# One key load a head, maxima by masked copies, and the output turned inside the last head of an attention

## What was changed

- **Keys:** Wk's columns are reordered on the host to (feature, head), `k_parts_d` has one copy of a part for each of the six terms, written by six DMAs, each as soon as its part is done, and a head's keys come by one DMA of 96 rows.
- **Maxima:** `max_row` copies all 12 rows into the query tile of query head h, times a mask that keeps three of them and zeroes nine. Four such copies of ScalarE a head stand behind the exponentials of steps 4, 5 and 6 (two). `m_rows`, the 32 small DMAs and GpSimd's three memsets are gone. TensorE's first scores of a head wait for all four copies.
- **Order of SyncE:** what stood behind `load_maxima` moves up, the expert's weights among it.
- **First exponentials:** `exps(0, 0)` and `exps(0, 1)` go ahead of `split_hi(0, 7)` and `split_hi(0, 8)`.
- **Output:** in the last head three of the four chunks of the output are turned in steps 1, 3 and 5; products with Wo of the first tiles go between the last turn of pv and the last chunk.
- **Experts:** `strengths` goes one quarter earlier, and `logits` is done in two halves, before the third and the fourth quarter.

```diff
 def load_keys(sp, early, kv):
     slot = kv % RING
-    for i, (_, kj) in enumerate(TERMS):
-        sp.dma_start(early.k_st[slot][AD * i:AD * (i + 1)], early.k_parts_d[kj, kv * AD:(kv + 1) * AD]
-                     ).then_inc(early.st_in[slot], 16)
+    sp.dma_start(early.k_st[slot][0:ROWS], early.k_parts_d[:, :, kv].rearrange("i d t -> (i d) t")
+                 ).then_inc(early.st_in[slot], 16)
...
-            sp.wait_ge(early.k_part3, NB)
-            sp.dma_start(early.k_parts_d.rearrange("j p t -> p j t"), early.k_parts[:]).then_inc(early.k_out, 16)
+            for part, done in enumerate((early.k_part1, early.k_part2, early.k_part3)):
+                sp.wait_ge(done, NB)
+                for i, (_, kj) in enumerate(TERMS):
+                    if kj == part:
+                        sp.dma_start(early.k_parts_d[i].rearrange("d v t -> (d v) t"), early.k_parts[:, part, :]
+                                     ).then_inc(early.k_out, 16)
...
             silu(0, 2, hid[:, 0, :], hid[:, 1, :])
+            exps(0, 0)
+            exps(0, 1)
             split_hi(0, 7)
             split_hi(0, 8)
-            exps(0, 0)
-            exps(0, 1)
...
                 sp.wait_ge(sc_ready, 8 * (kv - RING + 1))
                 load_keys(sp, early, kv)
                 load_queries(kv)
-                load_maxima(kv - 1)
                 load_expert(kv - RING)
...
-            def max_rows(kv):
+            def max_row(kv, s, h):
                 act.wait_ge(mT_ready, kv + 1)
                 rows = slice(ROWS, ROWS + MROWS)
-                nc.scalar.copy(m_rows[rows, :], odd_ps[rows, :]).then_inc(m_row_done, 1)
+                nc.scalar.activation(q_st[s][rows, h, :], odd_ps[rows, :], ACT.Copy, scale=head_mask[rows, h:h + 1]
+                                     ).then_inc(m_row_done, 1)
...
                 for n in range(2, 8):
                     exps(kv, n)
-                    if n == 4 and more:
-                        max_rows(kv + 1)
+                    for h in {4: (0,), 5: (1,), 6: (2, 3)}.get(n, ()) if more else ():
+                        max_row(kv + 1, (s + 1) % RING, h)
...
+            def turned(k):
                 dve.wait_ge(aT_ready, k + 1)
-                nc.vector.tensor_copy(attnT[:, k, :], banks[k]).then_inc(aT_done, 1)
+                nc.vector.tensor_copy(attnT[:, k, :], banks[k % 2]).then_inc(aT_done, 1)
+
+            for k in range(KD - 1):
+                turned(k)
+            normalise(KVH - 1)
+            turned(KD - 1)
...
                 if n == 0:
-                    pe.wait_ge(max_in, REP * 16 * (kv + 1))
+                    pe.wait_ge(m_row_done, REP * kv + REP)
...
+            for n in range(8):
+                values(KVH - 1, 1, n)
+                if n < 6:
+                    scores(KVH - 1, 1, n + 2)
+                if n in (1, 3, 5):
+                    turn_chunk((n - 1) // 2)
             pe.wait_ge(wo_in, 16)
+            out_product(0, 0)
+            turn_pv(KVH - 1)
+            out_product(0, 1)
+            out_product(0, 2)
+            turn_chunk(KD - 1)
+            for k in range(KD - 1):
+                out_product(1, k)
+            out_product(0, KD - 1)
+            out_product(1, KD - 1)
+            for t in range(2, TT):
                 for k in range(KD):
+                    out_product(t, k)
...
-                    if e == 0 and f == 2:
+                    if e == 0 and f == 1:
                         strengths()
-                    if e == 0 and f == 3:
-                        logits()
+                    if e == 0 and f >= 2:
+                        logits(f - 2)
```

More of the change, by code:

```diff
@@ L326, in _ @@
             for name, dst in (("wk", early.wk), ("ctxT", early.ctxT), ("wv", early.wv), ("wq", early.wq),
-                              ("ident_b", early.ident_b[:])):
+                              ("ident_b", early.ident_b[:]), ("head_mask", early.head_mask[:])):
                 sp.dma_start(dst, A[name]).then_inc(early.loaded, 16)
@@ L1043, in keys @@
             def keys(b):
-                pe.wait_ge(early.loaded, 5 * 16)
+                pe.wait_ge(early.loaded, 6 * 16)
                 if b == 0:
@@ L1101, in attention_ffn_block @@
                  sc_ps[1][:, 0, :], sc_ps[1][:, 1, :], pv_ps[:], odd_ps[:]]
-        ident, ident_b = early.ident, early.ident_b
+        ident, ident_b, head_mask = early.ident, early.ident_b, early.head_mask
         ctxT, wq = early.ctxT, early.wq
@@ L1162, in attention_ffn_block @@
         wo_in = sem("wo_in"); expert_in = [sem(f"expert_in{i}") for i in range(2 * NE)]; small_in = sem("small_in")
[L1163 removed]
+        q_out = [sem(f"q_out{i}") for i in range(2)]; out_done = sem("out_done2")
         xT_ready = sem("xT_ready"); xT_even = sem("xT_even"); xT_odd = sem("xT_odd")
@@ L1189, in _ @@
             sp.wait_ge(early.ones_set, RING)
-            sp.wait_ge(early.k_out, 16)
+            sp.wait_ge(early.k_out, 16 * len(TERMS))
             load_keys(sp, early, 0)
@@ L1206, in load_queries @@
                                  q_parts_d[kv, 0:run].rearrange("j d h t -> (j d) h t")).then_inc(st_in[s], 16)
-            def load_maxima(kv):
-                s = kv % RING
-                sp.wait_ge(m_row_done, kv + 1)
-                for h in range(REP):
-                    rows = slice(ROWS + 3 * h, ROWS + 3 * h + 3)
-                    sp.dma_start(q_st[s][rows, h, :], m_rows[rows, :]).then_inc(max_in, 16)
             for part, done in enumerate((part1_done, part2_done, part3_done)):
@@ L1269, in _ @@
             pool.wait_ge(halves_set, 1)
-            for s in range(RING):
-                nc.gpsimd.memset(q_st[s][ROWS:P], 0.0).then_inc(zero_set, 1)
-            pool.wait_ge(zero_set, RING)
             pool.wait_ge(early.v_done, 3)
@@ L1355, in _ @@
             nc.scalar.copy(lead[:, 5:6], minus_half[:, 0:1]).then_inc(pv_done, 1)
-            max_rows(0)
+            act.wait_ge(early.loaded, 6 * 16)
+            for h in range(REP):
+                max_row(0, 0, h)
             def head(kv, s, more=True):
@@ L1450, in _ @@
             head(KVH - 2, 0, True, False)
-            head(KVH - 1, 1, False, False)
-            for k in range(KD):
+            def turned(k):
                 dve.wait_ge(aT_ready, k + 1)
-                nc.vector.tensor_copy(attnT[:, k, :], banks[k]).then_inc(aT_done, 1)
+                nc.vector.tensor_copy(attnT[:, k, :], banks[k % 2]).then_inc(aT_done, 1)
[3 more added lines that the diff above has]
+            turned(KD - 1)
             def statistics(n, t):
@@ L1656, in _, with turn_chunk, out_product @@
             head(KVH - 2, 0, 3, True, False)
-            head(KVH - 1, 1, 3, False, False)
-            pe.wait_ge(attn_done, KVH + 1)
-            turn(attn, aT_ready, 0)
-            pe.wait_ge(wo_in, 16)
-            pe.wait_ge(aT_done, KD)
-            for t in range(TT):
+            def turn_chunk(k):
+                pe.wait_ge(attn_done, 2 * k + 3)
+                if k < 2:
+                    pe.wait_ge(smax_done, 16 * KVH + 2)
+                else:
+                    pe.wait_ge(aT_done, k - 1)
+                for t in range(TT):
+                    ins = nc.tensor.transpose(banks[k % 2][:, t * P:(t + 1) * P], attn[:, t, k * P:(k + 1) * P], ident[:])
+                ins.then_inc(aT_ready, 1)
+            def out_product(t, k):
+                pe.wait_ge(aT_done, k + 1)
+                ins = nc.tensor.matmul(banks[2 + t], attnT[:, k, t * P:(t + 1) * P], wo[:, k, :],
+                                       start=k == 0, stop=k == KD - 1)
+                if k == KD - 1:
+                    ins.then_inc(o_ready, 1)
+            for n in range(8):
[4 more added lines that the diff above has]
+                    turn_chunk((n - 1) // 2)
+            pe.wait_ge(wo_in, 16)
+            out_product(0, 0)
[8 more added lines that the diff above has]
+            for t in range(2, TT):
                 for k in range(KD):
-                    ins = nc.tensor.matmul(banks[4 + t], attnT[:, k, t * P:(t + 1) * P], wo[:, k, :],
-                                           start=k == 0, stop=k == KD - 1)
-                ins.then_inc(o_ready, 1)
+                    out_product(t, k)
             for t in range(TT):
@@ L1684, in strengths, with logits @@
                 ins.then_inc(str_ready, 1)
-            def logits():
+            def logits(half):
                 pe.wait_ge(chain, TT + 4)
                 pe.wait_ge(x2T_done, KD)
-                for t in range(TT):
+                for t in range(half * TT // 2, (half + 1) * TT // 2):
                     for k in range(KD):
@@ L1795 @@
     parts["ctxT"] = rows_k(w["ctx_4096"].reshape(CT, D).T)
-    parts["wk"], parts["wv"] = rows_k(w["L0_xattn_Wk"]), rows_k(w["L0_xattn_Wv"])
+    wk = w["L0_xattn_Wk"].reshape(D, KVH, AD).transpose(0, 2, 1).reshape(D, KVW)
+    parts["wk"], parts["wv"] = rows_k(wk), rows_k(w["L0_xattn_Wv"])
+    parts["head_mask"] = np.zeros((P, REP), np.float32)
```

(2 more changed lines are left out.)

21 lines of the change are left out of this document (9 added, 12 removed).

## What the kernel has to compute

```python
q = (query @ Wq).reshape(b, sq, 32, 16).transpose(0, 2, 1, 3)
k = (key @ Wk).reshape(b, sk, 8, 16).transpose(0, 2, 1, 3)
v = (value @ Wv).reshape(b, sk, 8, 16).transpose(0, 2, 1, 3)
k = jnp.repeat(k, 4, axis=1)
v = jnp.repeat(v, 4, axis=1)
probs = softmax(einsum('bhqd,bhkd->bhqk', q, k) * 16 ** -0.5)
out = einsum('bhqk,bhkd->bhqd', probs, v).reshape(b, sq, 512) @ Wo
x = layernorm(x + out)
# then: router logits from x and the ratio of two mean |x|, top 2 of 3 experts,
# expert(x) = act(x @ w1 + b1) @ w2 + b2, weighted sum, layernorm
```

## Baseline

| | us |
|---|---|
| median of 3 runs | 1050.34 |
| lowest and highest | 1048.71, 1053.23 |
| the profiled execution | 1052.21 |
| its span | 1050.4 |

### Its profile

The page is one execution under the profiler, slowest core; times in us unless marked ns, Lnnn a source line. Parts: engine busy times, 40 slices in busy tenths (PEclk is TensorE's granted clock), DMA queues, the critical chain, the costliest instruction groups (busy, mean ns, idle before and its releaser), DMA issues. The chain is left out here.

```text
span 1050.4 us, 19048 instructions
## 1 busy us (share of the span) xinstructions
PE 977.9 (93%) x5842; PEld 724.0 (69%) x5842; DVE 826.3 (79%) x1338; ACT 619.9 (59%) x1066; POOL 480.7 (46%) x363
## 2 busy tenths in 40 slices
PE   5579999999999999999999999999998899988997
PEld 4467877878787787878778787878774132324876
DVE  5898979989897998999799898978765777726354
ACT  4587677585767758575775857577433166670320
POOL 1045635644563564456355446636652005552321
PEclk9899999999999999999999999999999599998999
DMA  5545444544444343445435344445103433320001
GB/s 176 183 163 164 148 141 131 159 131 129 159 151 140 122 168 123 137 147 162 132 127 170 120 140 141 168 146 196 51 1 94 115 115 100 97 76 0 1 1 41
DMA packets 44545, 127.74 MB, mean 122 GB/s; under 512 B 7424, under 2 KB 10080, under 8 KB 43360
## 3 DMA queue, kind: packets, MB, share of 16 engines
q1 hardware_dynamic: 44512, 127.32, 37.3%
HBM read 123.40 MB, written 3.80 MB: 121 GB/s over the span
## 5 line engine op out<-in xcount | busy, mean ns | idle before, releaser
L356 POOL TENSOR_TENSOR y_tmp<-y_tmp,gate 128x512 f32<-128x512 f32 x64 | 130.3, 2035 | 224.6 <-DVE y_tmp L695 224.6
L886 PE MATMUL proj_ps<-h_hi,w_hi 128*128 128x512 f32 x568 | 229.4, 404 | 0.5 <-DVE w_lo L646 0.5
L656 DVE SCALAR_TENSOR_TENSOR conv_acc<-proj_ps,conv_w,conv_acc 128x510 f32<-128x510 f32 (+2 forms) x237 | 176.8, 746 | 61.3 <-ACT conv_acc L431 37.7
L886 PE MATMUL proj_ps<-h_hi,w_lo 128*128 128x512 f32 x568 | 222.0, 391 | 0.0
L886 PE MATMUL proj_ps<-h_lo,w_hi 128*128 128x512 f32 x568 | 221.6, 390 | 0.0
L431 ACT ACTIVATE conv_acc<-proj_ps,conv_b,conv_w 128x512 f32<-128x512 f32 x79 | 61.4, 777 | 161.6 <-PE proj_ps L886 161.1
L646 DVE TENSOR_TENSOR w_lo<-w_raw,w_hi 128x512 fp32r<-128x512 f32 x144 | 136.6, 970 | 13.0 <-ACT w_hi L423 13.0
L886 PEld LDWEIGHTS proj_ps<-h_hi,w_lo 128*128 128x128 f32 x568 | 106.6, 188 | 23.9
L886 PEld LDWEIGHTS proj_ps<-h_hi,w_hi 128*128 128x128 f32 x568 | 106.7, 188 | 22.5 <-issue 1.8
L886 PEld LDWEIGHTS proj_ps<-h_lo,w_hi 128*128 128x128 f32 x568 | 106.9, 188 | 20.1
L349 POOL TENSOR_TENSOR off_mat<-off_mat,cb_off 128x512 f32<-128x512 f32 x64 | 82.9, 1296 | 61.0 <-DVE cb_off L722 61.0
(11 more groups left out here) (279 smaller groups left out, 1719.2 us busy)
## 6 DMA issues: line engine op xcount, KB each, us to landing
w_raw<-in_w_main SPq DMA_DIRECT2D x72, 512.0 KB, 3.3
m_mat<-acs_rows SPq DMA_DIRECT2D x64, 512.0 KB, 5.2
wo_raw<-in_w_out SPq DMA_DIRECT2D x32, 512.0 KB, 3.4
off_mat<-exp_acs SPq DMA_DIRECT2D x64, 256.0 KB, 4.3
w<-in_w SPq DMA_DIRECT2D x6, 1024.0 KB, 5.3
early_space<-in_ctxT SPq DMA_DIRECT2D x1, 2048.0 KB, 8.6
k_st<-k_parts_d SPq DMA_DIRECT2D x48, 32.0 KB, 4.0
q_parts_d<-q_parts SPq DMA_DIRECT2D x24, 64.0 KB, 2.0
```

The source lines that it names most:

```text
L356: nc.gpsimd.tensor_tensor(y_tmp[:, u % 2, :], y_tmp[:, u % 2, :], gate[:, u % 2, :], ALU.mult).then_inc(gated, 1)
L656: ins = nc.vector.scalar_tensor_tensor(acc[:, :, k:], src[:, :, :SEQ - k], conv_w[:, col, KC - 1 - k], acc[:, :, k:], ALU.mult, ALU.add)
L886: ins = nc.tensor.matmul(ps[:], w[:, n % WR, k, :], h[:, k, :], start=k == 0 and i == 0, stop=k == KD - 1 and i == 2)
```

## A guess before measuring

The first block was taken as bound by its matmuls, leaving the first 60 us, the attention and the turn into the experts. Terms summed to -13.6 us: 1038.6 profiled, 1036.7 for a median, range 1031 to 1046.

## Measured

Run time went down by 1.2%.

Before and after were timed beside each other: 1051.78 us before (median of 4 runs, 1048.71 to 1055.73) and 1039.13 us after (median of 4, 1037.96 to 1039.78). The ratio is 0.9876, with a 95% interval of 0.9839 to 0.9913. The profiled execution took 1039.5 us, with a span of 1037.7; that of before had 1052.2 and 1050.4.

What follows compares the result with a forecast made beforehand.

Steps and rivals of the forecast that it cites:

- First exponentials: Start of the kernel: exponentials ahead of the casts start 2.65 us earlier, carried on to the end; -2.7 us.
- One key load, no small loads: Attention: fewer SyncE issues send queries out earlier, so the row scores' wait goes in five heads; -6.6 us.
- First scores: Head 0: the idle in front of the first scores goes, as they wait only for ScalarE and row scores; -0.8 us.
- Masked copies: Attention: four ScalarE copies of 0.69 us a head come slightly late; +1.0 us over heads 0 to 5, +0.6 in head 6.
- Two chunks in the last head: Last head: two chunks of four transposes stand in steps 1 and 3, where TensorE is the bound; +0.9 us.
- Tail: Last values to the output product's end: TensorE busy throughout, 15.1 us in place of 19.45; -4.4 us.
- Logits in halves: First expert: halves with 12 products between should keep the clock from falling behind the tiny matmuls; -1.6 us.
- the third: Rival: the clock behaves otherwise around the logits or head 0; 1040 us, or 1034 the other way; chance 0.15.
- The first: Rival: ScalarE becomes the attention's bound, copies taking 0.78 us and costing 3.3 and 1.4; 1039.8 us; chance 0.13.
- The second: Rival: the early lead is lost before 100 us to a weight or row load; 1039.4 us; chance 0.10.
- The fourth: Rival: the one key DMA is the bound and row scores of five heads wait; up to 1060 us; chance 0.04.
- the fifth: Rival: another wait ends as late as the queries', so at most half of 6.6 is won; 1040 us; chance 0.08.

Runs made afterwards that it cites:

- e3: The changed kernel with the first two exponentials behind the two casts again; 1038.95 us, ratio 0.9897.
- e7: e2's kernel with the loads of the expert, gate_r, gate_b and b2 issued ahead of the small loads; 1034.90 us, ratio 0.9838.
- e11: The kernel before with one unused SBUF tensor of 16 bytes a partition allocated where the change has its head mask; one run, 1050.23 us.
- e2: The changed kernel with the maxima by one ScalarE copy and four small DMAs a head again, one key load kept; 1041.12 us, ratio 0.9906.
- e5: The kernel before with only SyncE's order changed: loads of the expert, gate_r, gate_b and b2 ahead of the small loads; 1047.42 us, ratio 0.9957.
- e1: The changed kernel with its key load cut back into six loads a head; 1038.24 us, ratio 0.9888.
- e8: The changed kernel run again, unaltered; 1036.95 us, ratio 0.9865.
- e4: The changed kernel with all logits in one piece again and the strengths one place later; 1038.47 us, ratio 0.9892.
- e6: The changed kernel with the expert's load issued right ahead of the next head's keys; 1041.44 us, ratio 0.9915.
- e10: e9's kernel with the logits' exponential behind the first expert's first three pairs of activations; 1032.85 us, ratio 0.9839.
- e12: The changed kernel with the last head's masked copies made by VectorE in place of ScalarE; one run, 1034.05 us.
- e9: e7's kernel with head 0's maxima by four masked copies of ScalarE and head 7's by four of VectorE; 1034.59 us, ratio 0.9848.

## Looking back

### Why the prediction was right, and where it was not

The forecast for the profiled execution was 1038.6 us, and it took 1039.5; for the median it was 1036.7, and it came to 1039.13, inside the range of 1031 to 1046. More than half of that 2.4 us is the base: the median of before came out at 1051.78 beside it, not at 1050.34. The sum of -13.6 against -12.7 looks better than its terms are.

*First exponentials (forecast -2.7, measured -1.6 to -2.0).* The exponentials did start 2.66 us sooner behind the Silu, 2.38 of it by this edit (e3). The step that failed is that VectorE's row carries all of it to 66 us: 0.4 to 0.8 us are lost again by the fifth gate activation, so that the ten profiles with the early exponentials gain 1.6 to 2.0 against e3. That is near the lower bound, ScalarE's lead of 2.0: the Silu of the next tile starts 7.94 us behind the first one, 9.87 in e3. TensorE's clock averages 0.55 between 55 and 60 us in the changed kernel where it was 0.72, but this is not the whole cause: in e7 it is 1.00 there, and 0.41 us are lost all the same (38.45 from the exponentials to the gate activation, against 38.04 in e3). The attention's start still came 3.27 us sooner, but of this 0.65 was the execution's own start, and 0.8 lies between the fifth gate activation and the turn of x, where e11 shows the shifted addresses as the main part.
The Trainium skill (ScalarE: Activation LUTs, What ACT_TABLE_LOAD costs) asks for 2.66 us from the Silu's end, thus 49.15. The trace has 47.79, with a load of 1.28 directly behind the Silu, so it disagrees, as the rows of before did.

*One key load, no small loads (forecast -6.6).* The stall went, but the reason I gave is only a part of it. I wrote that the five key issues were what counts, that the queries' row keeps its 5.23 us to use, and that the expert's load only moves out of the way. The step that failed is that reading of the 5.23 us: with the expert's load left ahead, queries that go out sooner land later, 5.3 us after their issue (e2) in place of 3.6. In the kernel before, moving the large loads alone wins 3.9 us in heads 1 to 5 (e5); cutting the issues alone wins 0.6 by the profile of e2, or 2.2 without the fall of its clock, where my sum had 6.6. With the loads moved, the five issues are worth 1.6 us (e1) to 3.3 (e7 against e5). In e5 the 5.23 us are 4.85 (861.14 to 865.99). The size came out because both repairs were in the same change: without the copies' cost it is 72.29 - 65.15 = 7.1 (e7), or 6.4 from e11. For a kernel with one of them alone my working would have missed by several us.
The Trainium skill (DMA: Bandwidth & Descriptors, Queues, rings and completion order) has all of SyncE's transfers share one ring on each DMA engine, consumed in ring order. By that rule a load issued behind a megabyte waits for it, and the traces agree: 5.3 us to landing behind it, 3.4 ahead of it.

*First scores (forecast -0.8, measured -0.86).* Right (-1.06 in e8); e2 and e7 have 34.3 us again with small loads.

*Masked copies (forecast +1.0 in heads 0 to 5 and +0.6 in head 6).* A copy takes 0.68 us as estimated (0.69), and head 6 lost 0.68. In heads 1 to 5 the term was mis-sized: 0.37 us a head, 1.85 in five. The visible wait is 0.16 a head; the rest is in TensorE's busy time, 13.22 us a head in e8 against 13.03 in e7 at the same full clock, and what lengthens it isn't shown. A head takes 13.36 us, where I had named 13.1 to 13.3 as the sign of being right.

*Two chunks in the last head (forecast +0.9).* 0.72 in e8 (9.93 against 9.21). The first profile had 1.43; the difference is the clock behind the three short waits in head 6. Of six profiles with the same copies there (the first, e1, e3, e4, e6, e8) two show it, the first and e4.

*Tail (forecast -4.4, measured -4.66).* Right, step by step: no gap in 14.8 us, and nothing uncovered in any of the profiles.

*Logits in halves (forecast -1.6, measured -0.8 to -1.2).* Where the clock falls behind the whole logits, the halves save it: 1.36 us for twelve products between e4 and e8. I had taken the fall as certain; in e5 it does not come, and there this edit would win nothing. The sum also left out what becomes late next once these products run at the full clock: the logits' exponential, on ScalarE ahead of the first expert's activations, costs 0.40 us, and e10 takes it away. The stretch itself is no fine measure: in the kernels with halves it is 17.95 (e12) to 19.50 us (e9), mostly by the clock in the first twelve products.

Of the rivals, the third was partly there: the clock moved stretches of head 0, head 6 and the first expert by 0.4 to 1.3 us between executions of kernels with the same order. The first was there in part, with 0.37 us a head of its 0.55, though a copy takes 0.68 us and not 0.78. The second was not: the attention starts 3.27 us sooner. The fourth was not either: the one key load lands in 3.1 to 3.2 us. Nor was the fifth: no wait of its size took the place of the queries'.

### What to carry to other kernels

Before counting a queue's issues as the price of a late transfer, look at what was issued just ahead of it: a large load that nobody needs soon delays the landing of what is issued behind it (by 1.4 to 1.9 us here), and moving it behind them is one line. Take work from a queue to an engine only where that engine has slack in that very step; the same copy was free ahead of head 0 on ScalarE and in head 6 on VectorE, and cost 0.4 to 0.7 us elsewhere. When a change is right in total, run its parts one by one: here two causes of one stall were repaired at once, and one of them had all the credit. And before a part's stretch is compared between profiles, compare TensorE's granted clock in it: in e2 a fall of the clock hid 1.6 us of what one key load a head had won.

### What the runs showed of the hardware

- Sixteen more bytes a partition in SBUF ahead of the kernel's tiles, unused, made a loop of 697.5 us shorter by 0.7 to 0.8 us in the one profile of it. The means of its three forms of input product are 404, 391 and 390 ns in the kernel before, and 403, 390 and 389 in e11 and in the changed kernel. Why these addresses are better wasn't tried.
- The granted clock falls behind short waits in one execution and not in the next of the same kernel: in head 6 it was 0.62 from 922 to 926.5 us in one profile and 1.00 in the other, with the same waits ahead of it. Behind a wait of 1.8 to 2.0 us in head 1 it was 0.68 in e2 and 1.00 in the kernel before. Behind 32 matmuls with 3 columns it was 0.61 to 0.65 over the next twelve products in three profiles and 1.00 in e5.
- Queries of 192 KB land 3.0 to 3.5 us after their issue with nothing large ahead, 3.5 to 3.6 us if 1024 KB were issued ahead of six key loads, and 4.8 to 5.3 us if 1024 KB were issued 0.4 to 0.5 us ahead of one.
- A copy of 12 partitions by 512 elements from PSUM with a scale per partition takes 0.68 us on ScalarE; four on VectorE take 2.78 us.
